# Expert weights split during attention and expert outputs scattered to their tokens

## What was changed

In attention, each iteration now also loads half of one expert's raw weights (1536 of 3072 columns), ScalarE writes the rounded half, GpSimd the remainder, and both are stored. The context tiles go from four resident ones to a ring of two that is loaded again in each iteration. The negated maximum is scaled by a tensor_scalar in place of a tensor_tensor. Each normalized row gets four tags (two weights and two expert numbers). At the end of the router stage the first two experts' weights and the first four row tiles are brought on chip. The expert stage loads ready weights into a ring of four, gathers each tile's tagged rows one at a time eight tiles ahead, multiplies the output by its weight as it leaves PSUM, and scatters it to the line of its token; its steps are written out instead of looped. The combine stage is gone: the expert stage ends by loading two lines per token in order and adding them to the residual, which stays on chip.

```diff
-        cxs = [m.sb(f"cx{b}", [P, 2, KC, S], F32R) for b in range(B)]
+        cxs = [m.sb(f"cx{i}", [P, 2, KC, S], F32R) for i in range(2)]
...
+        ew = m.sb("expert_w", [P, 2, HALF_COLS], F32R)
...
+                def load_ctx(i):
+                    sp.dma_start(cxs[i % 2][:, :, :, :].bitcast(F32), ctxT[i % B]).then_inc(s_cx[i % 2], 16)
+
+                def load_expert(i):
+                    e, half = divmod(i, 2)
+                    cut = 3 if half == 0 else 1
+                    raw_w = ew[:, 1, :].bitcast(F32)
+                    for g, src in enumerate((Wg, Wu)):
+                        rows = src[e][0:3 * P, :] if half == 0 else src[e][3 * P:DIM, :]
+                        to = raw_w[:, 0:cut * 2 * EXPERT_INNER].rearrange("p (k g n) -> p k g n", k=cut, g=2)[:, :, g, :]
+                        sp.dma_start(to, rows.rearrange("(k p) n -> p k n", p=P)).then_inc(s_ein, 16)
+                    if half:
+                        to = raw_w[:, 2 * EXPERT_INNER:HALF_COLS].rearrange("p (k n) -> p k n", n=DIM)
+                        sp.dma_start(to, Wd[e].rearrange("(k p) n -> p k n", p=P)).then_inc(s_ein, 16)
+
+                def store_expert(i):
+                    e, half = divmod(i, 2)
+                    sp.wait_ge(s_elo, i + 1)
+                    sp.dma_start(split_w[e][:, :, half * HALF_COLS:(half + 1) * HALF_COLS],
+                                 ew[:, :, :].bitcast(F32)).then_inc(s_est, 16)
...
+                    if i + 2 < PAIRS * B:
+                        sp.wait_ge(s_v, 2 * i + 2)
+                        load_ctx(i + 2)
+                    if i:
+                        sp.wait_ge(s_est, 16 * i)
+                        load_expert(i)
...
+                    store_expert(i)
...
+                def expert_hi(i):
+                    act.wait_ge(s_ein, 80 * (i // 2) + (32, 80)[i % 2])
+                    act.copy(ew[:, 0, :], ew[:, 1, :].bitcast(F32)).then_inc(s_ehi, 1)
...
+                    expert_hi(i)
...
+                def split_expert(hp, b, i):
+                    if b == B - 3 and hp < PAIRS - 1:
+                        pool.wait_ge(s_wo, hp + 2)
+                    if b == B - 2 and hp < PAIRS - 1:
+                        pool.wait_ge(s_w, 2 * (hp + 2))
+                    raw_w = ew[:, 1, :].bitcast(F32)
+                    pool.wait_ge(s_ehi, i + 1)
+                    pool.tensor_tensor(ew[:, 1, :], raw_w, ew[:, 0, :].bitcast(F32), ALU.subtract).then_inc(s_elo, 1)
...
-                    dve.tensor_tensor(bias[:, n:n + 1], nmax[:, n:n + 1], rq[:, n:n + 1], ALU.mult).then_inc(s_max, 1)
+                    dve.tensor_scalar(bias[:, n:n + 1], nmax[:, n:n + 1], rq[:, n:n + 1], None, ALU.mult).then_inc(s_max, 1)
...
-WRING = 3
...
+WRING = 4
+EXPERT_INNER = 256
+TAGGED = DIM + 4
+EXPERT_COLS = 3 * (DIM // P) * EXPERT_INNER
+HALF_COLS = EXPERT_COLS // 2
+SPARE = B * S
+LED = 4
+READY = 2
+LINES = SPARE + TILES * P
...
+                sp.wait_ge(s_tags, 1)
+                sp.dma_start(xrows[:, DIM:TAGGED].rearrange("(n p) d -> p n d", p=P), tags[:, :, :],
+                             allow_slow_non_contiguous=True).then_inc(s_tagsout, 16)
+                for e, held in ((0, 2 * IC), (1, 3 * IC)):
+                    sp.wait_ge(s_u, held)
+                    sp.dma_start(lead.w[:, e, :, :].bitcast(F32), split_w[e]).then_inc(s_ledw[e], 16)
...
+                pool.wait_ge(s_planned, 1)
+                pool.wait_ge(s_tagsout, 16)
+                for i in range(2):
+                    pool.wait_ge(s_rowsout[i], 16 * B // 2)
+                for k in range(LED):
+                    pool.indirect_dma_start(lead.rows[:, k, :], None, xrows,
+                                            bass.IndirectOffsetOnAxis(plan.source[:, k:k + 1], 0)).then_inc(s_ledrows, 16)
...
+                def load(e):
+                    sp.dma_start(w[:, e % WRING, :, :].bitcast(F32), split_w[e]).then_inc(s_load[e % WRING], 16)
+
+                def loaded(e):
+                    if e >= READY:
+                        sp.wait_ge(s_load[e % WRING], 16 * (e // WRING + (0 if e % WRING < READY else 1)))
+                    sp.sem_inc(s_w, 1)
+
+                for e in range(READY, WRING):
+                    load(e)
+                for e in range(WRING):
+                    loaded(e)
+                for e in range(WRING, EXPERTS):
+                    end = sp.value_load(plan.ends[0:1, e - WRING:e - WRING + 1], min_val=1, max_val=TILES)
+                    wait_apart(sp, s_y, end, s_pace)
+                    load(e)
+                    loaded(e)
+                sp.wait_ge(s_y, TILES)
+                for k in range(TILES - YS, TILES):
+                    scattered(sp, k)
...
+                for c in range(CHUNKS):
+                    for j in range(2):
+                        lines = partr[j][c * CT * P:(c + 1) * CT * P, :]
+                        sp.dma_start(piece(c, j), lines.rearrange("(t p) d -> p t d", p=P)).then_inc(s_part[j][c], 16)
...
+                def gather(k):
+                    if k >= ROWS:
+                        pool.wait_ge(s_xt, k - ROWS + 1)
+                        pool.wait_ge(s_weight, k - ROWS + 1)
+                        pool.wait_ge(s_offset, k - ROWS + 1)
+                    if k >= AHEAD:
+                        rows_in(pool, k - AHEAD)
+                    pool.indirect_dma_start(rows[k % ROWS][:, :], None, xrows,
+                                            bass.IndirectOffsetOnAxis(plan.source[:, k:k + 1], 0)
+                                            ).then_inc(s_gather[k % AHEAD], 16)
+
+                def scatter(k):
+                    pool.wait_ge(s_yout, k + 1)
+                    pool.wait_ge(s_target, k + 1)
+                    if k >= YS:
+                        scattered(pool, k - YS)
+                    pool.indirect_dma_start(parts, bass.IndirectOffsetOnAxis(target[:, k:k + 1], 0),
+                                            yout[k % YS][:, :], None).then_inc(s_put[k % YS], 16)
+
+                for k in range(LED, AHEAD):
+                    gather(k)
+                for k in range(TILES):
+                    if k + AHEAD < TILES:
+                        gather(k + AHEAD)
+                    scatter(k)
...
+                def y_out(k):
+                    act.wait_ge(s_y, k + 1)
+                    act.wait_ge(s_weight, k + 1)
+                    if k >= YS:
+                        scattered(act, k - YS)
+                    act.activation(yout[k % YS][:, :], ps_y[k % 2][:, :], ACT.Copy,
+                                   scale=weight[:, k:k + 1]).then_inc(s_yout, 1)
...
+                def own_weight(k):
+                    rows_in(dve, k)
+                    tags = rows[k % ROWS]
+                    dve.scalar_tensor_tensor(share[k % 2][:, :], tags[:, DIM + 2:DIM + 4], plan.expertf[:, k:k + 1],
+                                             tags[:, DIM:DIM + 2], ALU.is_equal, ALU.mult).then_inc(s_share, 1)
+
+                def weigh(k):
+                    dve.wait_ge(s_share, k + 1)
+                    dve.tensor_tensor(weight[:, k:k + 1], share[k % 2][:, 0:1], share[k % 2][:, 1:2],
+                                      ALU.add).then_inc(s_weight, 1)
+
+                def choice(k):
+                    dve.scalar_tensor_tensor(offset[k % 2][:, :], rows[k % ROWS][:, DIM + 3:DIM + 4], plan.expertf[:, k:k + 1],
+                                             stride[:, :], ALU.is_equal, ALU.mult).then_inc(s_offset, 1)
+
+                def aim(k):
+                    dve.wait_ge(s_offset, k + 1)
+                    dve.tensor_tensor(target[:, k:k + 1], offset[k % 2][:, :], plan.targetf[:, k:k + 1],
+                                      ALU.add).then_inc(s_target, 1)
...
+                for c in range(CHUNKS):
+                    row = xs[:, c * CT:(c + 1) * CT, :]
+                    dve.wait_ge(s_part[0][c], 16)
+                    dve.tensor_tensor(row, piece(c, 0), row, ALU.add).then_inc(s_first, 1)
+                    dve.wait_ge(s_part[1][c], 16)
+                    dve.wait_ge(s_first, c + 1)
+                    dve.tensor_tensor(row, piece(c, 1), row, ALU.add).then_inc(s_sum, 1)
```

More of the change, by code:

```diff
@@ L344, in _ @@
                 load_ffn(0, 0)
[L345 to L346 removed]
+                load_ctx(1)
+                load_expert(0)
                 sp.wait_ge(s_q, 2)
@@ L2025, in stage_norm_router @@
         slotf = m.sb("slotf", [P, N, 2])
+        slot = m.sb("slot", [P, N, 2], mybir.dt.uint32)
+        tags = m.sb("tags", [P, N, 4])
+        spare = m.sb("spare", [P, 1])
+        taken = m.sb("taken", [P, TILES])
+        sourcef = m.sb("sourcef", [P, TILES])
         part_i = m.sb("part_i", [P, 2, N, 2], I32)
@@ L2416, in _, with __init__ @@
+                own.after(dve.tensor_scalar(taken[:, :], taken[:, :], -1.0, 1.0, ALU.mult, ALU.add))
+                own.after(dve.tensor_scalar(over[:, :, 0], iota_sb[:, 0:TILES], float(P), spare[:, 0:1], ALU.mult, ALU.add))
```

(157 more changed lines are left out.)

281 lines of the change are left out of this document (65 added, 216 removed).

## The computation

```python
# attention (16 heads, D=128), for each of 4 sequences
q, k, v = rmsnorm(x @ Wq), rmsnorm(ctx @ Wk), ctx @ Wv
x = x + softmax(q @ k.T * scale) @ v @ Wo
...
# mixture of experts: 16 experts, 2 of them per token, inner width 256
probs = softmax(xn @ Wr.T + bias)
weight, expert = top_k(probs, 2); weight = weight / (weight.sum() + 1e-9)
for e in range(16):
    h = silu(xn @ Wg[e]) * (xn @ Wu[e])
    y += share_of(e) * (h @ Wd[e])
x = x + y + shared_expert(xn)
```

## Baseline

| what | value |
|---|---|
| median of 3 timed runs | 2625.6 us (2624.64 to 2628.68) |
| profiled execution: its own time / span | 2629.47 / 2627.7 us |
| granted TensorE clock over the span | 0.923 |
| TensorE matmul busy | 2282.5 us, 87% |
| VectorE, ScalarE, GpSimd busy | 1788.1, 1277.5, 1358.8 us |
| HBM read / written | 289.99 / 71.30 MB |

### Profiler output for the unedited kernel

The page is one execution under the profiler, slowest core; times in us unless marked ns, Lnnn a source line. Parts: engine busy times, 40 slices in busy tenths (PEclk is TensorE's granted clock), DMA queues, the critical chain, the costliest instruction groups (busy, mean ns, idle before and its releaser), DMA issues. The chain is left out here.

```text
span 2627.7 us, 32519 instructions
## 1 busy us (share of the span) xinstructions
PE 2282.5 (87%) x10784; PEld 1765.5 (67%) x10785; DVE 1788.1 (68%) x3239; ACT 1277.5 (49%) x2275; POOL 1358.8 (52%) x1104
## 2 busy tenths in 40 slices
PE   3699999999999999998783998998998879478980
PEld 2588888888888888887542665665665547356770
DVE  6467777767677776766774998898988866312323
ACT  2344445544455544444483757657666531234430
POOL 0233333333333333333393988979979932488314
PEclk7799999999999999999886999999999978789995
DMA  7513232122323122220457656464555320755317
GB/s 288 209 61 113 89 113 89 66 92 89 113 89 112 63 95 89 89 89 21 143 210 243 183 183 210 177 199 164 206 180 183 105 96 33 249 188 181 114 51 264
DMA packets 136734, 363.15 MB, mean 138 GB/s; under 512 B 21264, under 2 KB 58768, under 8 KB 118416
## 3 DMA queue, kind: packets, MB, share of 16 engines
q1 hardware_dynamic: 123504, 328.30, 36.0%
q0 software_dynamic: 6320, 20.71, 2.4%
q10 hardware_dynamic: 6768, 12.32, 1.2%
HBM read 289.99 MB, written 71.30 MB: 137 GB/s over the span
## 5 line engine op out<-in xcount | busy, mean ns | idle before, releaser
L638 POOL TENSOR_SCALAR att_probs<-att_probs,att_recip 128x512 f32<-128x512 f32 x256 | 179.9, 706 | 537.2 <-DVE att_recip L705 537.1
L1806 POOL TENSOR_TENSOR mix_drive<-mix_du,mix_rows 128x512 f32<-128x512 f32 x256 | 326.8, 1283 | 47.4 <-DMA mix_rows<-bc_d 13.7
L1878 DVE TENSOR_TENSOR_SCAN mix_state<-mix_state,mix_drive 128x512 f32<-128x512 f32 x256 | 312.8, 1222 | 29.5 <-POOL mix_drive L1806 17.4
L562 ACT ACTIVATE att_probs<-att_s,att_bias,att_rq 128x512 f32<-128x512 f32 x256 | 200.2, 783 | 266.4 <-DVE att_bias L701 266.4
L1658 ACT ACTIVATE mix_state<-mix_delta,mix_a 128x512 f32<-128x512 f32 x256 | 175.8, 690 | 227.8 <-DVE mix_drive L1889 187.9
L1791 POOL TENSOR_TENSOR mix_y<-mix_y,mix_drive 128x512 f32<-128x512 f32 x180 | 230.9, 1283 | 45.8 <-DVE mix_drive L1889 45.6
L1567 PE MATMUL mix_down<-mix_wd,mix_hT 128*128 128x512 f32 x512 | 233.2, 598 | 7.9 <-DVE residual_x L1909 7.9
L700 DVE TENSOR_REDUCE att_nmax<-att_s 128x1 f32<-128x512 f32 x256 | 175.1, 684 | 66.2 <-PE att_s L101 66.2
L741 DVE TENSOR_TENSOR att_pT<-att_pt,att_pT 128x512 fp32r<-128x512 f32 x256 | 170.1, 686 | 66.7 <-ACT att_pT L568 63.6
L568 ACT CAST att_pT<-att_pt 128x512 fp32r<-128x512 f32 x256 | 144.1, 592 | 133.6 <-PE att_pt L419 129.5
L99 PE MATMUL att_w<-att_w_qkv,att_cx 128*128 128x256 f32 x512 | 159.5, 311 | 28.6 <-DVE att_w_qkv L687 28.6
(11 more groups left out here) (354 smaller groups left out, 6722.0 us busy)
## 6 DMA issues: line engine op xcount, KB each, us to landing
att_xn<-normT SPq DMA_DIRECT2D x32, 2048.0 KB
mix_gu<-guT SPq DMA_DIRECT2D x64, 1024.0 KB
mix_rows<-bc_d SPq DMA_DIRECT2D x128, 256.0 KB, 5.0
guT<-att_ffnT SPq DMA_DIRECT2D x32, 512.0 KB, 6.2
mix_wd<-wdT SPq DMA_DIRECT2D x16, 1024.0 KB, 7.9
slots<-exp_y ACTq DMA_DIRECT2D x47, 256.0 KB
normT<-nrm_outT SPq DMA_DIRECT2D x4, 2048.0 KB, 10.1
exp_raw<-in_L_ffn_Wg SPq DMA_DIRECT2D x16, 512.0 KB
```

The lines of the kernel that those rows point to most:

```text
L562: act.activation(probs[:, n, :], ps_s[n % 2][:, :], ACT.Exp, bias=bias[:, n:n + 1], scale=rq[:, n:n + 1], accum_out=sums[:, n:n + 1]).then ...
L638: pool.tensor_scalar(probs[:, n, :], probs[:, n, :], recip[:, n:n + 1], 1.0, ALU.mult, ALU.mult).then_inc(s_pn, 1)
L1806: pool.tensor_tensor(drive[q % RING][:, :], du[i % DUS][:, :], rows[g % ROWS][:, 0, :], ALU.mult).then_inc(s_drive, 1)
L1878: dve.tensor_tensor_scan(h[:, :], h[:, :], drive[q % RING][:, :], 0.0, ALU.mult, ALU.add).then_inc(s_scan, 1)
```

## On the chip

Run time went down by 3.4%.

The kernel after takes 2537.3 us (2534.64 to 2541.64, 4 runs) against 2626.9 us (2624.64 to 2628.68, 4 runs) before: 89.5 us less, a ratio of 0.9661 with an interval of 0.9644 to 0.9678. The profiled executions took 2534.64 and 2629.47 us, with spans of 2532.9 and 2627.7 us.

A forecast was written before the change was run, and what follows sets the result against it. Attention was taken as bound by TensorE (397.1 of 400 us busy). 2625.6 - 68 (expert stage) - 14 (tail) - 3 (dropped store) + 8 (attention) = 2549, given as 2555 us for some DMA loss; range 2525 to 2592.

The forecast's parts named there:

- The expert stage: From its setup through its 47 tiles: 326 us before, 254 us plus 4 us to start after, so 68 us saved.
- waits for GpSimd's split weights: At the start of the expert stage before: TensorE idles for weights still being split, 13.5 and 4.6 us.
- waiting for the copied row: In the expert stage before: TensorE waits 18.7 us in all for the copied row; gone after the change.
- the 5.4 us assumed: Expert stage after: time for each tile, 254 us in all, against 5.5 us a tile at full clock before.
- DMA traffic: Expert stage after: close to the limit of 350 GB/s or so, softened by the four-slot ring; some loss allowed.
- The prediction's 4.5 MB per 13 us: Expert stage after: the DMA traffic expected for each expert, against a limit of 350 GB/s or so.
- The tail: After the last expert product: 58 us before, about 44 us after with plain loads, so 14 us saved.
- The router stage: The store of the mixed rows is dropped, which saves 3 us.
- Attention: charged 8 us: Added ScalarE copy and GpSimd subtraction should hide; 8 us charged for small stalls and the last store before attention ends.
- The feared collision of GpSimd with VectorE: Attention: GpSimd's 3.4 us subtraction holds up VectorE's operations by 3 us in every iteration; part of the slower case.
- The other side: GpSimd holds up VectorE in attention and weight loads make TensorE wait in the experts: about 2640 us; slower given 0.05.

## Looking back

### Why the prediction was right in its range, and where its account was wrong

The forecast was 2555 us in a range of 2525 to 2592, on a sum of 2549; the kernel takes 2537.3 us. The direction and the stage were right, and the sum was 12 us too high.

**The main cause.** In the stretch between the first and the last expert product TensorE does the same matmuls and is idle for 12.1 us in place of 50.7, and the matmuls take 239.1 us in place of 246.8, at a mean granted clock of 0.99 in place of 0.91: 46.3 us. The first product comes 19.5 us sooner after the router stage, and the tail behind the last product is 19.8 us shorter. Together these are 85.6 of the 94.8 us between the profiled executions. Ready weights do not bring this by themselves. With the weights split in attention and loaded ready, and the old expert stage otherwise kept, the kernel took 2681.3 us, 57 us more than before: twelve of its 3.1 MB loads had an output store right behind them that took 9.7 to 10.4 us to free the single output buffer, and ScalarE waited 76.7 us for stores in place of 24.1. A second output buffer took 41 us of that back (2639.9 us). The other way round, the kernel after with one output buffer in place of four took 2606.4 us, 69 us more. The gain needs an expert stage that can hold outputs while a load runs. Weights and rows on chip at its start add to it: without that head start the first product came 13.7 us later (the kernel took 2558.4 us, 21 us more, of which some 9 us are attention at a lower clock).

**The expert stage: size right, reason wrong.** From the last router addition to the last expert product, 68 us were predicted and 65.8 measured (322.8 to 257.0 us). The prediction put 13.5 us of waits for GpSimd's split weights at the start of the stage; they are three waits after 2400 us. It credited the 18.7 us of waiting for the copied row to the pace of every tile; it is one wait ahead of the first product. It did not name the largest wait inside the stage, 19.0 us, nor the granted clock, which gave 7.8 us. And it never named the output buffer, which costs 69 us when three of the four are missing. A tile after costs 251.2 / 47 = 5.34 us, against the 5.4 us assumed. That the sum fits is therefore in part luck.

**The wait of 19.0 us.** This largest wait inside the old stage ends with a stretch of 18.0 us in which ScalarE did nothing although its input was ready, while GpSimd issued 26 gathers back to back. Three changed kernels show the same picture. When GpSimd announced eight row tiles sooner in the kernel before, the wait became one of 11.4 us that again ended just behind the gathers, and the time was 2620.7 against 2624.0 us. With ready weights and two output buffers, where 29 gathers follow each other, it was 23.0 us. With smaller groups of rows in that kernel the gathers went on to 2330 us, and it was 27.1 us. In the kernel after, where the gathers are issued one tile at a time, no such stretch is left. ScalarE's idle time and the gathers go together in all of these; what holds ScalarE is not shown, and no run changed the gathers alone in the kernel after.

**DMA traffic.** The prediction saw the stage come close to the DMA limit and counted on the ring of four. The limit was reached only in part: 342 to 347 GB/s in the first 150 us at shares of 0.91 to 0.92, then 180 and 71 GB/s, and 267 GB/s at a share of 0.71 over the whole stretch, with TensorE waiting 6.5 us in all for weights. The prediction's 4.5 MB per 13 us does not fit its own pace: 47 tiles for 16 experts at 5.4 us are 15.9 us per expert, or some 283 GB/s. What this traffic cost was the delay of small transfers: 9.7 to 10.4 us for a 256 KB store issued within 0.9 us behind a 3.1 MB load, at most 3.3 us for one issued between loads. The store was on ScalarE's queue and the load on SyncE's. The Trainium skill says in "DMA: Bandwidth & Descriptors", section "Issuing engines are not separate DMA queues", that transfers started by different engines run on the same 16 DMA engines and interleave; the trace agrees as far as the shared engines go, as the second queue did not keep the store from waiting about as long as a load takes (11.4 us to landing in the kernel after).

**The tail.** 14 us were predicted and 19.8 measured. The step was right, 12.6 MB of plain transfers (8.4 in, 4.2 out) in place of 16.8 MB (12.6 in, 8.4 of it by 32 gathers, and 4.2 out). It was undersized because the rate rose too: over the whole tail the DMA engines moved 284 GB/s at a share of 0.79 before and 322 GB/s at 0.87 after. At the old rate the 13.1 MB counted in the new tail would take 46 us, an estimate from these figures, so that fewer bytes give some 14 us and the rate some 6. No run isolates the tail.

**The router stage.** 3 us were predicted for the dropped store of the mixed rows. From the end of attention's last addition to the last router addition 990.0 us passed before and 992.3 after. In the kernel before with only its rows announced sooner, which leaves this stretch as it was, it took 995.3 us; a term of 3 us cannot be seen here.

**Attention: charged 8 us, costs at most about 3.** The profiled execution even spent 8.0 us less there, 1102.2 in place of 1110.2 us, but that goes with the granted clock, 0.989 against 0.979: the product of the two is 1090 and 1087. In five other kernels with the new attention it took 1107.0 to 1111.2 us. The gain of 8 us in place of a charge of 8 us is luck of the execution, and it is most of the 18 us by which the terms of the sum fell short of the 94.8 us. The ScalarE copy (1.48 us) and the GpSimd subtraction (3.51 us) in each iteration hide behind TensorE, which stays 99% busy. The feared collision of GpSimd with VectorE did not come: VectorE's operations kept their lengths, and its busy time went from 291.8 to 282.9 us in 400 through the shorter form of the scaling. That form by itself changed nothing in the time (2626.6 against 2624.3 us).

**The other side.** About 2640 us was given for the case that GpSimd holds up VectorE and weight loads make TensorE wait. A time like this did come with half of the change, 2681.3 us with one output buffer and 2639.9 us with two, but not on that path: the output stores and the wait during the gathers made it, and late weights only 13.9 and 16.0 us of it.

**What stays open.** The kernel with ready weights and two output buffers still needs 308.7 us from the first to the last expert product, where the kernel after needs 251.2 and, without the head start, 249.7. Of the 57.5 us, 38 are three waits up to 2322 us (10.2, 4.9 and 23.0 us), 9.5 are later weights (16.0 against 6.5 us), and 5.5 are matmuls at a lower clock. How these divide between row tiles used without a copy, gathers spread over the stage, steps written out, the fourth weight slot and the third and fourth output buffer was not separated. The new outputs with weights still split in the stage were not tried, so how much of the gain needs ready weights is argued, not shown: the splits and the scatters would share GpSimd's order.

### What to carry to other kernels

When a change makes transfers larger or more frequent, look for every buffer of depth one that a small transfer has to empty: here 3.1 MB loads turned a 24 us wait into one of 76.7 us, and work saved on the engines came out as 57 us lost. Test the halves of a compound change apart before crediting one of them. Read the count in a line of waits beside its total: 18.7 us in one wait is a start to be prepared for, 18.7 us in 47 would be a rate. And when a line of waits names a buffer of a stage long over, look at what the other engines did at that time.

### What the runs showed of the hardware

In the kernel with ready weights and one output buffer, twelve 256 KB stores issued within 0.9 us behind a 3.1 MB load on another queue freed their buffer after 9.7 to 10.4 us, and one between loads within 3.3 us. Doubling the DMA traffic of a stage bound by TensorE, from 88 to 181 GB/s over 1080 us of attention, left its pace unchanged within 0.3% at equal granted clock. The granted clock of that same stretch differed from execution to execution, 0.979 to 0.989, which is worth 8 to 9 us here, as much as several of the terms that were argued over. In the expert stage the same 1120 matmuls took 239.1 us where TensorE was idle for 12.1 us among them and 262.5 us where it was idle for 90.8 us, at mean granted clocks of 0.99 and 0.85, so that a wait there cost more than its own length.
